# Four consecutive nodes of a graph in each partition, and both inputs x loaded ahead of the first weights

### What does this kernel compute?

```python
h = jnp.maximum(_layernorm(x, axis=-1), 0.0)
x = x + _L0_gnn_ref(h, adj, w, a1, a2)      # one head:   e = leaky_relu(s1 + s2^T), masked softmax, attn @ (h w), elu
h = jnp.maximum(_layernorm(x, axis=-1), 0.0)
x = x + _L1_gnn_ref(h, adj, Wq, Wk, Wv, Wo) # eight heads: softmax of masked q k^T / sqrt(32), attn @ v, relu, Wo
h = jnp.maximum(_layernorm(x, axis=-1), 0.0)
x = x + _L2_gnn_ref(h, adj, W, a)           # eight heads: leaky_relu(s_i + s_j), masked softmax, attn @ v, elu
h = jnp.maximum(_layernorm(x, axis=-1), 0.0)
x = x + _L3_gnn_ref(h, adj, Wq, Wk, Wv, Wg, bg)  # eight heads as L1, then a sigmoid gate between c and its input
```

### What does the change do?

Node n now sits in partition n // 4, as row n // 4 of tile n % 4. The two rows of x that a half load brings to a partition then lie next to each other in memory (2 KB), as do the two rows of adj (4 KB) and the two of a result's half (2 KB); the last step's results still go out tile by tile, 1 KB a partition. The columns of adj have to follow the same order: the mask's instruction reads adj with a step of four int32 elements along its inner dimension and writes the mask in one piece. The loads of w0 transposed and a1, a2 deal their rows out as two consecutive ones to a partition (2 KB for w0 transposed), and both x are issued ahead of them; w0 itself, still in 1 KB pieces, comes after.

```diff
@@ sync engine, loads
             def load_x(g):
                 for j in range(2):
-                    half = x_in[g, 2 * P * j:2 * P * (j + 1), :].rearrange("(t p) d -> p t d", p=P)
-                    sp.dma_start(x[g][:, 2 * j:2 * j + 2, :], half).then_inc(x_loaded[g][j], 16)
+                    mine = x_in[g, :, :].rearrange("(p t) d -> p t d", p=P)[:, 2 * j:2 * j + 2, :]
+                    sp.dma_start(x[g][:, 2 * j:2 * j + 2, :], mine).then_inc(x_loaded[g][j], 16)
...
             def load_adj(g):
                 for j in range(2):
                     sp.dma_start(adj[g].rearrange("p (t n) -> p t n", t=NT)[:, 2 * j:2 * j + 2, :],
-                                 adj_in[g, 2 * P * j:2 * P * (j + 1), :].rearrange("(t p) n -> p t n", p=P))\
+                                 adj_in[g, :, :].rearrange("(p t) n -> p t n", p=P)[:, 2 * j:2 * j + 2, :])\
                         .then_inc(adj_loaded[g][j], 16)
 
             load_x(0)
-            load_w(w0t_s, w0t, w0t_loaded)
-            load_w(a12[:, :, :], a12_in, w0t_loaded)
+            load_x(1)
+            for dst, src in ((w0t_s, w0t), (a12[:, :, :], a12_in)):
+                sp.dma_start(dst, src.rearrange("(p c) n -> p c n", p=P)).then_inc(w0t_loaded, 16)
             load_w(w0_s[:, :, 0:D], w0, w0_loaded)
-            load_x(1)
             load_adj(0)
             load_adj(1)
@@ sync engine, results
-                        sp.dma_start(out[g, P * t:P * t + P, :], hn[g][:, t, :]).then_inc(out_stored, 16)
+                        sp.dma_start(out[g, :, :].rearrange("(p t) d -> p t d", p=P)[:, t, :], hn[g][:, t, :])\
+                            .then_inc(out_stored, 16)
...
-                    half = out[g, 2 * P * j:2 * P * (j + 1), :].rearrange("(t p) d -> p t d", p=P)
+                    half = out[g, :, :].rearrange("(p t) d -> p t d", p=P)[:, 2 * j:2 * j + 2, :]
@@ vector engine, mask
-                    half = slice(2 * N * j, 2 * N * (j + 1))
-                    vec.tensor_scalar(mask[g][:, :, :].rearrange("p t n -> p (t n)")[:, half], adj[g][:, half], 0.0,
+                    half = adj[g][:, 2 * N * j:2 * N * (j + 1)].rearrange("p (t k c) -> p t c k", t=2, c=NT)
+                    vec.tensor_scalar(mask[g][:, 2 * j:2 * j + 2, :].rearrange("p t (c k) -> p t c k", c=NT), half, 0.0,
                                       MASKED, op0=ALU.is_equal, op1=ALU.mult).then_inc(S["mask_ready"], 1)
```

### What did one profiled run look like?

How to read it: one execution, slowest core, us unless ns; L and a number is a source line. 1 busy time by engine, 2 the same in 40 slices (tenths; PEclk the granted TensorE clock), 3 DMA queues, 4 the chain that set the end, 5 groups by cost and what they waited for, 6 DMA issues and landing times.

```text
span 305.0 us, 7467 instructions; the slowest of 8 cores (304.0 to 305.0 us)
## 1 busy us (share of the span) xinstructions
PE 289.8 (95%) x2652; PEld 220.8 (72%) x2652; DVE 246.0 (81%) x625; ACT 219.2 (72%) x519; POOL 79.2 (26%) x138
## 2 busy tenths in 40 slices
PE   7999999999999999999988999899997999999993
PEld 6768767776777687789654767488965757877781
DVE  2778888989986789999894789999989458786734
ACT  1279865999996789964982388866788698787920
POOL 1400103300000254348426115605843100040000
PEclk9999999999999999999999999999999999999999
DMA  6990008171620380000002700054000360811012
GB/s 166 309 302 19 1 2 186 33 171 26 151 59 3 71 186 22 2 2 5 1 2 49 160 0 1 2 121 90 5 0 3 71 138 0 183 27 35 2 34 71
DMA packets 14938, 20.68 MB, mean 68 GB/s; under 512 B 2355, under 2 KB 7734, under 8 KB 14902
## 3 DMA queue, kind: packets, MB, share of 16 engines
q1 hardware_dynamic: 14902, 20.20, 27.3%
HBM read 6.56 MB, written 1.05 MB: 25 GB/s over the span
## 4 chain that ended last, share of the span: by engine, by line
PE 69%; DVE 14%; POOL 6%; issue 5%; ACT 4%; DMA 1%; SPq 0%; POOLq 0%; DVEq 0%; ACTq 0%
PE ptrans L1228 15%; PE pout L1255 8%; PE pmisc L1191 7%; PE pscore L1221 7%; PE pmisc L1236 5%; PE pmisc L1315 3%; PE pmisc L1146 3%; DVE edges L1013 3%; PE pmisc L1183 3%; PE ptrans L1332 3%; PE pmisc L1159 2%; PE pmisc L1269 2%; DVE probs L932 2%; PE pscore L1306 2%; PE pmisc L1306 2%
## 5 line engine op out<-in xcount | busy, mean ns | idle before, releaser
L777 ACT ACTIVATE probs<-probs,shift 128x512 f32<-128x512 f32 x128 | 91.7, 721 | 13.8 <-DVE shift L932 13.7
L932 DVE CUSTOM_DVE_ANT_0 probs<-pscore,mask 128x512 f32<-128x512 f32 x128 | 83.3, 684 | 11.1 <-PE pscore L1221 8.9
L1228 PE MATMUL ptrans<-ident,probs 128*128 128x128 f32 x544 | 79.0, 275 | 4.7 <-ACT probs_t L786 4.1
L1228 PEld LDWEIGHTS ptrans<-ident,probs 128*128 128x128 f32 x544 | 63.5, 141 | 23.2 <-issue 8.4
L786 ACT ACTIVATE probs_t<-ptrans 128x512 f32<-128x512 f32 x94 | 54.3, 594 | 11.9 <-PE ptrans L1228 11.0
L1221 PE MATMUL pscore<-stack 96*128 96x512 f32 x128 | 53.9, 472 | 1.3 <-DVE shift L932 1.2
L1013 DVE SCALAR_TENSOR_TENSOR edges<-pscore,steep_sj,edge_t 128x512 bf16<-128x512 f32 x60 | 40.2, 739 | 0.5 <-PE pscore L1322 0.5
L464 DVE COPY probs_t<-ptrans 128x512 f32<-128x512 f32 x34 | 23.0, 686 | 10.4 <-PE ptrans L1228 10.1
L579 POOL TENSOR_TENSOR rstd<-vare,power 128x4 f32<-128x4 f32 x8 | 8.9, 1114 | 78.2 <-DVE vare L882 78.2
L1255 PE MATMUL pout<-probs_t,val 128*32 128x256 f32 x480 | 29.0, 382 | 0.1
L1221 PEld LDWEIGHTS pscore<-stack 96*128 96x128 f32 x128 | 22.0, 190 | 6.2 <-issue 2.8
(11 more groups left out here) (156 smaller groups left out, 459.0 us busy)
## 6 DMA issues: line engine op xcount, KB each, us to landing
stack<-split SPq DMA_DIRECT2D x96, 128.0 KB, 2.4
probs_t<-in_adj SPq DMA_DIRECT2D x4, 512.0 KB, 9.8
x<-in_x SPq DMA_DIRECT2D x4, 256.0 KB, 5.1
result<-hn SPq DMA_DIRECT2D x3, 256.0 KB, 2.5
w_v<-in_wv SPq DMA_DIRECT2D x2, 256.0 KB, 8.4
w_qk<-in_wg SPq DMA_DIRECT2D x1, 512.0 KB, 4.5
ot<-in_w0t SPq DMA_DIRECT2D x1, 256.0 KB, 4.9
w_s<-in_w SPq DMA_DIRECT2D x1, 256.0 KB, 5.3
```

What stands on the lines that cost most here:

```text
L777: sc.activation(buf[:, :], buf[:, :], ACT.Exp, scale=-1.0, bias=shift[g][:, step[2]:step[2] + 1], accum_out=sums[g][:, b, t, head:head + 1 ...
L932: vec.tensor_tensor_reduce(out=probs[turn(step, SCORES) % RING][:, :], in0=pscore[turn(step, SCORE_BANKS) % 3][:, :], in1=mask[g][:, t, :] ...
L1228: last = nc.tensor.transpose(dst[:, P * c:P * c + P], src[:, P * c:P * c + P], ident[:, :])
```

### What were the times without the change?

| | before |
|---|---|
| time, median of 3 runs | 308.73 us (306.75 to 340.15) |
| time of the profiled execution | 306.9 us |
| its span, slowest core (all eight: 304.0 to 305.0) | 305.0 us |
| TensorE matmul busy | 289.8 us, 95% |
| VectorE busy | 246.0 us, 81% |
| ScalarE busy | 219.2 us, 72% |
| GpSimd busy | 79.2 us, 26% |
| DMA packets, all | 14938, 20.68 MB |
| DMA packets under 2 KB | 7734 |
| chain that ended last: TensorE / VectorE / DMA | 69% / 14% / 1% |

### What was expected?

The prediction took TensorE, almost without a gap after the first loads, to bound the kernel. About 0 for the loads and 0.3 us for the mask summed to about +0.3 us; forecast 308.0 us, 305.6 to 310.4.

### Faster or slower?

The edit cost 1.2% of the run time.

| | before | after |
|---|---|---|
| time, median of 12 runs each | 307.44 us (306.75 to 340.15) | 311.69 us (309.77 to 331.84) |
| ratio of after to before, 95% interval | 1 | 1.0117 (1.0090 to 1.0144) |
| time of the profiled execution | 306.9 us | 309.77 us |
| its span, slowest core | 305.0 us | 307.9 us |
| TensorE matmul busy | 289.8 us | 291.9 us |

The ratio leaves out executions in which some of the cores ran at a lower clock than the others; they make the highest times of both. 1.17% of 307.44 us is 3.6 us. The pieces did get longer: 1664 packets fewer, for the same 20.68 MB. None of it became time.

The account below looks back on a forecast made before the run.

Parts of the forecast that it names:

- A change within 2%: Whole kernel: the time stays within 2% of before, chance 0.90; faster or slower by over 2%, 0.05 each.
- The sum: Whole kernel: gains and losses together make about +0.3 us on the profile, set against the median of 308.73 us.
- the later load of w0 transposed: Kernel start: a load 1 us later starts the transposes about 0.7 us late; likeliest net with x about 0.
- The +0.5 us "at worst": Kernel start: the gain of 0.6 us on x is not passed on and becomes about +0.5 us.
- The gain on x: Graph 0's load at the chain's start: 2 KB pieces shorten it by 0.6 us out of 4.48.
- The mask: VectorE: steps of four may take 1.3 us each instead of 685 ns, 2.5 us more; 0.3 us counted for TensorE.
- results and adj in longer pieces: Loads of adj and stores of results: longer pieces lie off the chain and give nothing.
- its slower side: Load and mask: w0 transposed costs its full 0.7 us, all 2.5 us of slower masks reach TensorE, giving 311.9 us.

### Why the prediction missed

The prediction was 308.0 us, 305.6 to 310.4, no change; the kernel took 311.69 us against 307.44, a ratio of 1.0117 (1.0090 to 1.0144), and by this ratio 3.6 us slower. A change within 2% had been given 0.90, and that held; the range did not. The sum had been +0.3 us, and it was taken from 308.73 us, a median of three runs, where twelve gave 307.44.

The main cause is the new order of the loads, which accounts for about 2.6 of the 3.6 us. With graph 1's x (512 KB) ahead of w0 transposed and a1, a2, TensorE's first real work, the small product of these, started at 9.36 us instead of 7.63 in the mean of the cores, and everything behind it on TensorE moved with it. With the order alone put back the changed kernel fell to 1.0033 (1.0007 to 1.0060) of before; with the order alone changed the kernel before rose to 1.0174 (1.0151 to 1.0197).

- Step that failed: that the later load of w0 transposed costs "about 0 in the likeliest case", because its own pieces are longer and x is ready earlier. The small product began 1.7 us later and the transposes of x 1.8 us later (11.06 instead of 9.22 us in the mean), where 0.7 had been reckoned for a load that comes 1 us later. (The +0.5 us "at worst" does not follow from that 0.7.) On the slowest core of each kernel a1 and a2 were issued 0.8 us later and took 1.1 us longer to land, 1.9 in all.
- Under it lies a reading of one core for eight. The slowest core before, the one that was read, had 0.23 us to wait for the normalised x behind the small product, and so some slack there; on the other seven the transposes began 1.5 to 1.6 us after the small product began, which is that product and its idle matmuls. The late load therefore went on in full to the transposes. On the six cores that kept the full clock the first products with w0 began at 12.71 us in the mean, 1.4 us later than the 11.28 before; with the two others it is 13.08, 1.8 us later.
- Step that was missing: the clock. TensorE, left idle for the load, was granted half clock on two cores of the profiled execution, the two slowest, and the products with w0 began at 14.40 us on one of them and at 12.83 on a core whose small product had started no earlier. With 60 idle matmuls ahead of the small product in place of 34, so that TensorE hardly waited, no core fell in the profile and the time came to 1.0063 (1.0026 to 1.0100), although the small product began at 10.27 us in the mean, later still. That the clock costs time is shown; how much of the 2.6 us it is, is rough, as this interval and that of the changed kernel overlap slightly. The time is that of the slowest core, so one core that falls decides it.
- The gain on x, an estimate of 0.6 us, was not there. With the order put back and adj read straight for the mask, so that of the change only the longer pieces are left (the mask's columns are then in the order of the input, its rows are not), the normalisation of x began at 7.79 us in the mean of the cores (7.69 before), and the time was 0.9995 (0.9977 to 1.0013) of before.
- The mask, made from adj read with steps of four elements: the direction was right, the sizes partly. 1.3 us each had been reckoned, 2.5 us more in all; measured were 1.11 us and 1.7 in all. Of this 0.3 us were counted as reaching TensorE, and its trace shows 0.3 us of waiting in the first layer on every core, and none with the mask read straight. In time, with only the order put back, the kernel took 1.0033 of before, which is 1.0 us (0.2 to 1.8), and 0.9995 when the mask is read straight as well; what of the 1.0 us goes beyond the 0.3 seen in the trace is within the uncertainty. The Trainium skill, "SBUF — State Buffer", section on the DMA port swizzle, gives SBUF lines of 16 bytes and a penalty for each access that crosses to a new one; four int32 are 16 bytes, and the 1110 ns beside 685 agree. No run here tells that from a rate mode that is lost.
- That results and adj in longer pieces give nothing was right: they were off the chain, and with these alone left the time was that of before.

The 311.9 us that the prediction named for its slower side came near the measured time by luck: it put 2.5 us on the mask and 0.7 on the load, where the load order took about 2.6 us and the mask the 1.0 that is left, of which the trace shows 0.3.

### What carries over to other kernels?

Put first in the queue what the first real work of the engine that bounds the kernel waits for, however small: 2 KB behind 1280 KB landed 6.2 us after its issue, where behind 768 KB it had been 5.1 us. Before moving a load back, read on every core how long the engine that needs it had waited, not on the slowest alone. And count an idle stretch of TensorE twice, once for itself and once for the clock it may lose; fewer and longer DMA packets are worth nothing where no wait on them sets the end.

### What did the hardware show that was not expected?

- TensorE's clock fell to half after short waits early in the kernel, and not on every core. In the changed kernel it fell after 1.36 and 2.40 us of idling, and stayed full on cores that had idled 1.62, 1.75, 1.95 and 2.22 us. With 48 idle matmuls it fell after 1.11, 1.16 and 1.93 us, and not after 0.55 or less. In the kernel before, waits of 0.51 to 0.69 us had no such effect, nor had one of 1.08 us with the order put back. With the order alone changed in the kernel before it fell on six cores, after 1.54 to 4.06 us, and stayed full after 2.32 and 2.59 us. So the length of the wait alone does not say whether a core falls; what else decides it is open.
- One and the same start of a program landed its small load at different times: the small product began at 9.36 us in the mean of one profiled execution and at 10.22 in another.
- VectorE's making of the mask (a comparison and a multiplication, 1024 int32 to bf16) took 1.11 us read with steps of four and 0.69 read straight, 1.6 times as long. The Trainium skill, "VectorE: DVE Perf Modes", section on what auto-detection checks, grants two elements a cycle where a single source and the destination lie in SBUF with outermost dimensions both even; as the program writes it that dimension is 2 on both sides, and the rate fell all the same, so the measurement decides.
